# First cross attention of a decoder on one Trainium2 core: packed transposes of the weights, values by DMA, split row sums, output product between masks and scores

### Which function is being tuned?

```python
v = values.reshape(N, v_len, HEADS, HEAD_DIM)
k = keys.reshape(N, k_len, HEADS, HEAD_DIM)
q = queries.reshape(N, q_len, HEADS, HEAD_DIM)
v = jnp.einsum('nlhd,ed->nlhe', v, Wv)
k = jnp.einsum('nlhd,ed->nlhe', k, Wk)
q = jnp.einsum('nlhd,ed->nlhe', q, Wq)
energy = jnp.einsum('nqhd,nkhd->nhqk', q, k)
energy = jnp.where(mask == 0, jnp.float32(-1e+20), energy)
attention = jax.nn.softmax(energy / np.sqrt(EMBED).astype(np.float32), axis=3)
out = jnp.einsum('nhql,nlhd->nqhd', attention, v).reshape(N, q_len, EMBED)
return out @ Wo.T + bo
...
x = _layernorm(x + _L0_xattn_ref(ctx_1024, ctx_1024, x, mask_Bx1xSxS2_ik1, L0_xattn_Wv, L0_xattn_Wk, L0_xattn_Wq, L0_xattn_Wo, L0_xattn_bo), axis=-1)
```

### What does the change do?

In phase b the weights of the 16 heads are seen as one row of 1232 elements, padded to 1280, and turned in 10 transposes of 128 columns and three copies; a table of 13 pieces says which block of 128 belongs to which group of four heads. The values come by DMA for each item, laid out for these pieces by the host (128 rows of 1664 bytes), and GpSimd's copy of them goes, as do the bulk load of them and two memsets. ScalarE takes the exponentials of the last four heads straight from PSUM in four instructions that also give their sums; for the other twelve the old way stays, with the first half of each row added to the second on GpSimd before VectorE sums it. The copy of the attended values goes from ScalarE to VectorE, the output product goes to the next step, between the masks and the scores, and the scale is folded into the key matrix. The three weight matrices come from the host in block diagonal form.

```diff
+def attended():
+
+
+    last = lambda t: -(-308 * (t + 1) // 128)
+    chunks = [list(range(308 * t // 128, last(t))) for t in range(4)]
+    return [(c[i], t, i == 0, i == len(c) - 1) for i in range(max(map(len, chunks))) for t, c in enumerate(chunks) if i < len(c)]
...
+    PB, HK = 10, H * SC
+    TG = ((0, 4), (4, 8), (8, 10))
+    VH = 12
+    PIECES = attended()
...
+            def values(n, s):
+                done(sp, o_ps, n - 4, 4)
+                src = dram["ctxb"][bass.ds(n * 128, 128), :] if not isinstance(n, int) else dram["ctxb"][128 * n:128 * n + 128, :]
+                sp.dma_start(vb[:, s, :], src).then_inc(vb_in[s], 16)
...
-            nc.gpsimd.memset(vpad[:], 0.0).then_inc(cst, 1)
-            nc.gpsimd.memset(pT[:], 0.0).then_inc(cst, 1)
-            pool.wait_ge(cst, 2)
+            nc.gpsimd.memset(p[:, :, HK:PB * 128], 0.0).then_inc(cst, 1)
...
+            def halves(n, s):
+                done(pool, p_sb, n)
+                done(pool, rs_sb, n - 2)
+                ph = p[:, s, 0:VH * SC].rearrange("p (h k) -> p h k", k=SC)
+                half = SC // 2
+                nc.gpsimd.tensor_tensor(hs[:, s % 2, :, 0:half], ph[:, :, 0:half], ph[:, :, half:2 * half], ALU.add)
+                nc.gpsimd.tensor_copy(hs[:, s % 2, :, half:half + 1], ph[:, :, 2 * half:SC]).then_inc(hs_sb, 1)
+
             def normalize(n, s):
                 done(pool, rc_sb, n)
-                nc.gpsimd.tensor_tensor(p[:, s], p[:, s], rc[:, s % 2].unsqueeze(2).to_broadcast([S, H, SC]),
+                ph = p[:, s, 0:HK].rearrange("p (h k) -> p h k", k=SC)
...
-            def values(n, s):
-                done(pool, o_ps, n - 2)
-                dst = vpad[0:SC, s % 2, :].rearrange("p (j w) -> p j w", w=136)[:, :, 0:128].rearrange("p j (g w) -> p j g w", w=32)
-                src = st.CTX[:, n, :].rearrange("p (g j d) -> p j g d", j=4, d=HD)
-                nc.gpsimd.tensor_copy(dst[:, :, :, 0:HD], src).then_inc(v_sb, 1)
...
+            def masks(n, s):
+                pe.wait_ge(mb_sb, min(n // (N // MC) + 1, MC) if isinstance(n, int) else MC)
+                done(pe, sub_sb, n - 1)
+                for r in range(4):
+                    if r == 3:
+                        done(pe, e3_sb, n - 1)
+                    nc.tensor.matmul(ps_s[:, r, 0:4 * SC], identb[:], mb[:, n, :].unsqueeze(1).to_broadcast([S, 4, SC]),
+                                     start=True, stop=False)
...
+            def turn_p(n, s, c):
+                if c == 0:
                     done(pe, pn_sb, n)
-                if not isinstance(n, int) or 4 * n + j >= 2:
-                    pe.wait_ge(t_sb, n * 4 + (j - 1))
-                for g in range(4):
-                    last = nc.tensor.transpose(ps_t[:, j % 2, S * g:S * g + S], p[:, s, 4 * g + j, :], st.ident[:])
+                if not isinstance(n, int) or 3 * n + c >= 2:
+                    pe.wait_ge(t_sb, n * 3 + (c - 1))
+                a, b = TG[c]
+                for j in range(a, b):
+                    last = nc.tensor.transpose(ps_t[:, (3 * s + c) % 2, S * (j - a):S * (j - a) + S], p[:, s, 128 * j:128 * j + 128],
+                                               st.ident[:])
                 last.then_inc(t_ps, 1)
 
             def attend(n, s):
-                done(pe, v_sb, n)
+                pe.wait_ge(vb_in[s], 4 * n + (16 - 4 * s))
                 done(pe, r_sb, n - 1)
-                pe.wait_ge(t_sb, n * 4 + 4)
-                for j in range(4):
-                    for g in range(4):
-                        last = nc.tensor.matmul(ps_o[32 * g:32 * g + 32, 0:S], vpad[:, s % 2, 128 * j + 32 * g:128 * j + 32 * g + 32],
-                                                pT[:, s % 2, j, g, :], start=j == 0, stop=j == 3)
-                last.then_inc(o_ps, 1)
+                pe.wait_ge(t_sb, n * 3 + 3)
+                for i, (c, t, first, final) in enumerate(PIECES):
+                    last = nc.tensor.matmul(ps_o[32 * t:32 * t + 32, 0:S], vb[:, s, 32 * i:32 * i + 32], pT[:, s % 2, c, :],
+                                            start=first, stop=final)
+                    if final:
+                        last.then_inc(o_ps, 1)
 
             def output(n, s):
                 done(pe, oT_sb, n)
-                nc.tensor.matmul(ps_o[:, 256:256 + D], oT[:, s % 2, :], wvo[:], start=True, stop=True).then_inc(y_ps, 1)
+                nc.tensor.matmul(ps_o[:, 384:384 + D], oT[:, s % 2, :], wvo[:], start=True, stop=True).then_inc(y_ps, 1)
...
+                if plan.has(n):
+                    masks(n, s)
+                if plan.has(n - 5):
+                    output(n - 5, (s - 5) % 4)
...
+                flat = p[:, s, 0:VH * SC]
+                nc.scalar.activation(flat, flat, ACT.Exp).then_inc(p_sb, 1)
+
+            def exps_bank(n, s):
+                done(act, mx_sb, n)
+                done(act, rc_sb, n - 2)
+                done(act, t_ps, n - 4, 3)
+                for j in range(H - VH):
+                    h = VH + j
+                    last = nc.scalar.activation(p[:, s, SC * h:SC * h + SC], ps_s[:, 3, SC * j:SC * j + SC], ACT.Exp,
+                                                bias=mx[:, s % 2, h:h + 1], accum_out=rs[:, s % 2, h:h + 1])
+                last.then_inc(e3_sb, 1)
+
+            def copy_p(n, s, c):
+                a, b = TG[c]
+                act.wait_ge(t_ps, n * 3 + (c + 1))
+                if c == 0:
+                    done(act, o_ps, n - 2, 4)
+                nc.scalar.activation(pT[:, s % 2, a:b].rearrange("p j q -> p (j q)"), ps_t[:, (3 * s + c) % 2, 0:S * (b - a)],
+                                     ACT.Copy).then_inc(t_sb, 1)
 
             def step(n, s):
-                if plan.has(n - 1):
-                    exps(n - 1, (s - 1) % 4)
+                if plan.has(n - 3):
+                    copy_p(n - 3, (s - 3) % 4, 0)
                 if plan.has(n + 2):
                     rows_in(n + 2, (s + 2) % 4)
                 if s % 2 == 1 and plan.has(n + 3):
                     copy_keys(n + 3, (s + 3) % 4)
                 if plan.has(n - 3):
-                    copy_p(n - 3, (s - 3) % 4, 0)
                     copy_p(n - 3, (s - 3) % 4, 1)
+                if plan.has(n):
+                    exps_bank(n, s)
+                    exps(n, s)
+                if plan.has(n - 3):
+                    copy_p(n - 3, (s - 3) % 4, 2)
...
-                done(dve, p_sb, n)
-                nc.vector.tensor_reduce(rs[:, s % 2, :], p[:, s], AX.X, ALU.add).then_inc(rs_sb, 1)
+                done(dve, hs_sb, n)
+                nc.vector.tensor_reduce(rs[:, s % 2, 0:VH], hs[:, s % 2], AX.X, ALU.add).then_inc(rs_sb, 1)
                 done(dve, rs_sb, n)
+                done(dve, e3_sb, n)
                 done(dve, pn_sb, n - 2)
                 nc.vector.reciprocal(rc[:, s % 2, :], rs[:, s % 2, :]).then_inc(rc_sb, 1)
...
+                done(dve, e3_sb, n - 2)
                 sc = ps_s[:, :, 0:4 * SC].rearrange("p a (h k) -> p a h k", k=SC)
-                nc.vector.tensor_reduce(mx[:, s % 2], sc, AX.X, ALU.max).then_inc(mx_sb, 1)
+                nc.vector.tensor_reduce(mx[:, s % 2], sc, AX.X, ALU.max, negate=True).then_inc(mx_sb, 1)
                 done(dve, mx_sb, n)
-                done(dve, t_ps, n - 4, 4)
-                nc.vector.tensor_tensor(p[:, s].rearrange("p (a h) k -> p a h k", a=4), sc,
-                                        mx[:, s % 2].rearrange("p (a h) -> p a h", a=4).unsqueeze(3).to_broadcast([S, 4, 4, SC]),
-                                        ALU.subtract).then_inc(sub_sb, 1)
+                done(dve, t_ps, n - 4, 3)
+                nc.vector.tensor_tensor(p[:, s, 0:VH * SC].rearrange("p (a h k) -> p a h k", a=3, k=SC), sc[:, 0:3],
+                                        mx[:, s % 2, 0:VH].rearrange("p (a h) -> p a h", a=3).unsqueeze(3).to_broadcast([S, 3, 4, SC]),
+                                        ALU.add).then_inc(sub_sb, 1)
+
+            def outputs(n, s):
+                done(dve, o_ps, n, 4)
+                done(dve, y_ps, n - 2)
+                nc.vector.tensor_copy(oT[:, s % 2, :], ps_o[:, 0:S]).then_inc(oT_sb, 1)
...
+                if plan.has(n - 5):
+                    residual(n - 5, s)
                 if plan.has(n):
                     centre(n, s)
                 if plan.has(n - 4):
-                    residual(n - 4, s)
+                    outputs(n - 4, s)
...
+    for i, (c, t, _, _) in enumerate(pieces):
+        for h in range(4 * t, 4 * t + 4):
+            lo, hi = max(SC * h, 128 * c), min(SC * h + SC, 128 * c + 128)
+            if lo < hi:
+                ctxb[:, lo - 128 * c:hi - 128 * c, i, h - 4 * t] = context[:, lo - SC * h:hi - SC * h, h]
+    out["ctxb"] = ctxb.reshape(B * 128, len(pieces) * 32)
...
```

More of the change, by code:

```diff
@@ L460, in _ @@
                                            op0=ALU.mult, op1=ALU.mult)
+def attended():
+    last = lambda t: -(-308 * (t + 1) // 128)
```

(71 more changed lines are left out.)

2 lines of the change are left out of this document (removed).

### What does the profiler show before the change?

The page is one execution under the profiler, slowest core; times in us unless marked ns, Lnnn a source line. Parts: engine busy times, 40 slices in busy tenths (PEclk is TensorE's granted clock), DMA queues, the critical chain, the costliest instruction groups (busy, mean ns, idle before and its releaser), DMA issues. The chain is left out here.

```text
span 2177.0 us, 52954 instructions
## 1 busy us (share of the span) xinstructions
PE 1971.8 (91%) x18311; PEld 1402.0 (64%) x18311; DVE 1444.8 (66%) x3032; ACT 1142.9 (52%) x2079; POOL 773.3 (36%) x737
## 2 busy tenths in 40 slices
PE   7999689999979999999997999989999999994764
PEld 6999556667644444444445774458888888883543
DVE  5777589999944445545546964447777777774575
ACT  5777468888843333333335643345566666652233
POOL 1111256666623333333333420014444444441120
PEclk9999779999989999999999989999999999995776
DMA  4522300000014112111110007752222222221002
GB/s 170 146 39 39 81 19 8 7 9 7 3 39 159 45 78 78 42 75 78 73 45 1 0 2 299 304 189 86 85 84 84 76 82 84 84 61 50 1 9 69
DMA packets 124598, 157.09 MB, mean 72 GB/s; under 512 B 6556, under 2 KB 112284, under 8 KB 114716
## 3 DMA queue, kind: packets, MB, share of 16 engines
q1 hardware_dynamic: 123804, 155.67, 22.0%
q10 hardware_dynamic: 720, 0.46, 0.1%
HBM read 107.06 MB, written 49.05 MB: 72 GB/s over the span
## 5 line engine op out<-in xcount | busy, mean ns | idle before, releaser
L1485 POOL TENSOR_TENSOR e_pn<-e_p,e_rc 128x1232 f32<-128x1232 f32 x64 | 219.6, 3431 | 178.5 <-DVE e_rc L1718 178.5
L849 POOL TENSOR_TENSOR c_gu<-c_tb,c_sg 128x512 f32<-128x512 f32 x128 | 162.1, 1266 | 330.7 <-PE c_ps_y L894 164.1
L983 ACT ACTIVATE c_sg<-c_ps_a 128x512 f32<-128x512 f32 x160 | 95.6, 597 | 238.3 <-PE c_ps_b L879 238.1
L1570 PE MATMUL e_ps<-e_vo,EW 128*128 128x128 f32 x1280 | 175.3, 277 | 2.9 <-ACT EW L1638 2.9
L670 ACT ACTIVATE b_pT<-b_ps_t 77x512 f32<-77x512 f32 x256 | 145.0, 591 | 59.5 <-PE b_ps_t L602 54.7
L1539 PE MATMUL e_ps<-cT,e_g 128*128 (+1 forms) x1024 | 166.8, 296 | 5.2 <-ACT EW L1625 5.2
L878 PE MATMUL c_ps_a<-c_h,w_c_w 128*128 128x512 f32 x320 | 166.7, 603 | 0.0
L1638 ACT ACTIVATE EW<-e_ps 128x512 f32<-128x512 f32 (+1 forms) x192 | 99.9, 523 | 123.6 <-PE e_ps L1559 123.6
L879 PE MATMUL c_ps_b<-c_h,w_c_w 128*128 128x512 f32 x320 | 164.3, 595 | 0.0
L894 PE MATMUL c_ps_y<-c_gu,w_c_w 128*128 128x512 f32 x320 | 163.3, 592 | 0.5 <-POOL c_gu L849 0.5
L1570 PEld LDWEIGHTS e_ps<-e_vo,EW 128*128 128x128 f32 x1280 | 160.3, 193 | 3.8 <-issue 3.8
(11 more groups left out here) (383 smaller groups left out, 4347.9 us busy)
## 6 DMA issues: line engine op xcount, KB each, us to landing
e_vo<-vo_dram SPq DMA_DIRECT2D x64, 640.0 KB, 4.5
vo_dram<-e_vb SPq DMA_DIRECT2D x38, 1024.0 KB, 3.9
c_cb<-cb_dram SPq DMA_DIRECT2D x32, 1024.0 KB, 5.5
XT<-xT_dram SPq DMA_DIRECT2D x1, 3584.0 KB, 12.2
a_xa<-x_dram SPq DMA_DIRECT2D x1, 3584.0 KB, 22.0
sums_dram<-a_xa SPq DMA_DIRECT2D x14, 256.0 KB, 3.7
X<-sums_dram SPq DMA_DIRECT2D x7, 512.0 KB
CTX<-ctx_dram SPq DMA_DIRECT2D x1, 2464.0 KB
```

The source lines that it names most:

```text
L849: nc.gpsimd.tensor_tensor(gu[:, i % GR, :], tb[:, i % 2, :], sg[:, q, :], ALU.mult).then_inc(gp_sb, 1)
L1485: nc.gpsimd.tensor_tensor(pn[:, s % 2, 0:SC, :], p[:, s % 2].rearrange("p h k -> p k h"), rc[:, s % 2].unsqueeze(1).to_broadcast([S, SC, H ...
L1570: last = nc.tensor.matmul(ps_y[:, 0:D], pT[:, s % 2, j, :], vo[:, s, j, :], start=j == 0, stop=j == PC - 1)
```

### How fast was the old version?

| | before |
| --- | --- |
| time, median of 3 runs | 2184.51 us |
| the profiled execution | 2178.81 us, span 2177.0 us |
| TensorE busy | 1971.8 us, 91% |
| VectorE busy | 1444.8 us, 66% |
| ScalarE busy | 1142.9 us, 52% |
| GpSimd busy | 773.3 us, 36% |
| TensorE's mean granted clock | 0.945 |
| transposes of the weights (L602), x1024 | 148.7 us busy, 278 ns each |
| copies of the weights out of PSUM (L670), x256 | 145.0 us busy, 591 ns each |
| product with the reciprocals (L542), x64 | 144.1 us busy, 2251 ns each |

### What did the forecast say?

VectorE was taken to bound the kernel, with TensorE close behind. An item falling from 5.31 to 5.0 us saves 20 us over 64, memsets save 2, an extra step costs about 1: 2163 us, range 2136 to 2188.

### Faster or slower?

The kernel now needs 1.4% less time.

The changed kernel takes 2155.89 us (median of 4 runs, 2153.97 to 2157.27), against 2185.59 us for the kernel before in the same comparison: a ratio of 0.9864, 95% interval 0.9846 to 0.9881, or 29.7 us less.

The account below looks back on a forecast made before the run.

Parts of the forecast that it names:

- VectorE bounds the kernel before: Phase b: VectorE, busy 4.9 of 5.31 us an item, sets the pace and ends near 4.0 us after the change.
- TensorE is close behind: Phase b: TensorE, busy 5.0 us an item, loses about 1 us through six transposes and three small products fewer.
- ScalarE ends at 3.8 to 4.8 us: Phase b, per item: ScalarE's 4.3 us loses about 1.5 us and gains 1.0 to 1.9 us for four small exponentials.
- GpSimd 4.3 us: Phase b, per item: GpSimd's 3.6 us trades a 0.3 us copy for about 1 us of additions.
- the handoffs decide: Phase b after the change: no engine needs 5.3 us, so waits between engines set the item, taken as 5.0 us.
- The second ring: Phase b: chain through two copies and the four exponentials, which release the last bank's mask; 4.7 to 5.3 us an item.
- the first ring: Phase b: cycle of scores, maxima, subtraction, masks, output product and scores again, about 4.7 us an item.
- two memsets less save 2 us: Start: dropping the memsets saves 2 us more.
- one more step costs 1 us: End: one more step costs about 1 us.
- The DMA of the values has time: Phase b: the values' DMA, 213 KB an item, has four steps of time.
- The strongest way to the other side: Phase b: costly exponential sums stretch the second ring to 5.6 us, plus the output product: 2203 us; chance of slower 0.15.

### Why was the prediction right, and where it was not?

The main cause of the measured 29.7 us: each item of the cross attention takes 4.823 us instead of 5.229, 26 us for 64 items, and it takes two reliefs together to get there. VectorE was the limit, and the split of the softmax took it away: with the split undone, and with it the move of the copy of the attended values to VectorE, the kernel took 2182.05 us against 2182.34 for the one before, although TensorE was down from 95% to 81% busy and ScalarE from 81% to 65%. Once VectorE is relieved, the packing of the transposes counts: with the packing as a whole undone 7.6 us of the gain were left. More of that lies on ScalarE, which has one and a half of its four copies less, than on TensorE. With copies of that size put back on ScalarE alone the kernel took 2181.61 us against 2182.72, an item 5.210 us; with six more transposes an item, as many as before, and nothing else, it lost 9 us by the ratios, 7 us by the length of its items, and an item took 4.928 us. The added copies stand at a costly place, ahead of the third copy: they lengthened the item by 0.387 us, more than the 0.303 us of the packing as a whole, so the exact share of ScalarE isn't measured. Of those 0.303 us the six transposes are 0.105 by their own run; if the parts add up, 0.198 are left for the copies and the three small products, which were not run apart.

Point by point:

- *VectorE bounds the kernel before, and its time falls to about 4.0 us an item.* Right. Its sum measured 0.630 us where 0.54 was predicted, the subtraction 1.120 for 1.08, the copy it took over 0.281 for 0.28, and the maxima grew by some 0.06 us, which the prediction left out; it is 85.77% busy of 4.823 us, 4.14 us.
- *TensorE is close behind, and loses about 1 us of 5.0.* The first was read from its busy 94.96% and is misleading, and of the second 0.5 us came: 91.94% of 4.823 us is 4.43 us. The kernel with packed transposes and the old softmax had TensorE at 81.46% in an item of 5.271 us, no faster. "Perfetto Trace Analysis" of the Trainium skill, in "Identifying the Most-Contended Engine", says that TensorE's matmul busy share is no good measure of how near its limit it is. The trace agrees: the same list of products was busy for 4.29 us in that item of 5.271 us and for 4.43 us in the changed kernel's 4.823.
- *ScalarE ends at 3.8 to 4.8 us.* Right: 84.67% of 4.823 us is 4.08 us. The four exponentials with their sums start 0.30 us apart, 1.2 us in all, inside the 1.0 to 1.9 that were put down.
- *GpSimd 4.3 us.* Nearly: the additions took 1.007 us and the small copy beside them 0.209; it is busy for 4.44 us of an item.
- *After the change no engine is full and the handoffs decide: one ring (scores, maxima, subtraction, masks, output product) of 4.7 us, one through two copies and the four small exponentials of 4.7 to 5.3 us; 5.0 us an item was taken.* This term was mis-sized: the item came out at 4.823, in items of 4.74 and 4.91 in turn. The second ring is borne out in part: in the longer items the last bank's mask waits about 0.3 us for ScalarE, and with the sums of the small exponentials left out the item took 4.717 us. That the first ring holds the rest isn't shown. The item of before was read as 5.31 from two steps, where 56 give 5.229. So both lengths were put too high, by 0.18 and 0.08 us, and the two errors partly cancel, which was luck; the saving was put at 0.3 us an item, 20 us, and measured 0.406, 26 us.
- *At the start two memsets less save 2 us; at the end one more step costs 1 us.* The start is right in size: from phase a's last product to the first maxima it takes 16.7 us instead of 18.9, 2.1 less. The end was 1.3 us shorter, the wrong sign; why wasn't looked into.
- *The DMA of the values has time.* Right: 2.4 us to landing, and no wait for it in the list of waits from 400 to 500 us.
- *The strongest way to the other side: each exponential's sum costs extra, the second ring grows to 5.6 us an item and the kernel gets slower.* The sums do cost extra, an instruction of 0.235 us each that overlaps its neighbour, but without them the item shortened by 0.106 us only, to 4.717.

The measured 2155.89 us lies 7 us under the predicted 2163; 6 of them are the size of the item's saving.

What remains open is what holds the item at 4.7 us. With the output product ahead of the masks it was 4.856, without the extra sums 4.717, and GpSimd is 92 to 94% busy in both the changed kernel and the latter: 4.42 us of the 4.717, more than any other engine's. No run took work from GpSimd or from the ring of subtraction, masks, scores and maxima alone. The move of the values to a DMA of their own and the move of the output copy were not undone by themselves either.

### What carries over to other kernels?

In a pipeline where every engine meets every other once an item, relieving one engine gives only the distance to the next limit: here the changed kernel without the packing gained 7.6 us, without the split softmax nothing, with both 29.7. Look at what runs without any wait in front of it (here VectorE), not at the highest busy share (here TensorE); then price the second limit by loading each candidate alone, as six spare transposes (9 us) and one and a half spare copies (28 us) did here, and mind where in its list the load is put. A small instruction that releases a buffer for TensorE is worth a look at what stands ahead of it: with the spare copies in ScalarE's list TensorE stood still for 0.53 us before the last mask until the fourth small exponential was done. Moving such an instruction forward was not tried.

### What did the runs show of the hardware that was not expected?

An exponential on ScalarE that also gives its sum is two instructions: ACTIVATE of 77 columns, 353 ns, and ACTIVATION_READ_ACCUMULATOR, 235 ns, in pairs that start 0.30 us apart. The 353 ns fit what "ScalarE: Activation LUTs" of the Trainium skill gives in "Rules for kernel authors", about 0.3 us per ACTIVATE with a bias pointer and about 0.83 ns an element, by estimate 0.36 us.

ScalarE's instructions became longer where it was loaded more: in the kernel with the spare copies the small exponentials took 0.43 us at times against 0.33 to 0.37, and the copies of 512 columns 643 ns on average against 603. The sums have a part in it: without them the 128-element instruction with scale and bias took 491 ns instead of 544, and the copy of 256 columns 376 instead of 425. The cause wasn't examined.

The granted clock near phase a's start fell to 0.50 in the profiled executions of the changed kernel and of all six variants, and not in that of the kernel before, with the same code up to there. What it cost isn't shown: phase a ended 3.9 us later in the changed kernel, and 1.7 us earlier in the variant with the packing undone.
